# A fused adaLN attention and mixture-of-experts layer: the pooled-value product stacked into one single-pass matmul, new hand-written orders, and filler matmuls ahead of the first loop body

## Chip, cores and metric

The kernel runs on 1 NeuronCore of one Trainium2 chip. The metric is the device time of one execution in microseconds (us); lower is better. The time of the kernel before is the median of 3 runs.

## What is computed

A transformer layer with modulation, on x of 16 batches x 256 positions x 256 channels in float32, cut to what matters:

```python
mod = (silu(c) @ wmod).reshape(16, 6, 1, 256)         # sa, ca, ga, sb, cb, gb; ga, gb kept away from 0
h = layernorm(x) * (1 + ca) + sa
# attention: 16 heads, 4 key heads, 64 wide (32 plain + 32 rotary)
# the first 128 keys are averaged in 2 blocks of 64, the last 128 keys stay: 130 keys
scores = q_sem @ k_sem2.T / sqrt(32) + q_geo @ k_geo2.T / sqrt(32)
probs = softmax(where(k_pos <= pos, scores * exp(logit_scale), -1e9))
x = x + ga * (probs @ v2) @ Wo
h = layernorm(x) * (1 + cb) + sb
# feed-forward: router of 128 experts, top 4, each a mixture of 8 shared bases of 128
basis = silu(h @ w_gate) * (h @ w_up)                  # 8 bases, and a shared expert of 256
mixed = sum over the 4 experts of coeff * (mix[expert] @ basis)
x = x + gb * (mixed @ w_down + shared(h))
```

With 256 positions only the last 128 queries of a batch need full attention (130 keys: 128 of their own and 2 pooled). The first 128 queries see at most two pooled keys, so their attention output is one of three rows per batch.

## The kernel before, in words

There are 16 batches and 32 feed-forward tiles of 128 positions. A float32 product is made of three single-pass products of high and low halves (`mm3`, L520 to L522): high x high, low x high, high x low. ScalarE (ACT) copies a PSUM result to its rounded high half, VectorE (DVE) subtracts that to get the low half, TensorE (PE) multiplies. So nearly every step is a relay PE, ACT, DVE, PE, tied by semaphores, and each engine executes its own list in the order in which `build` writes it.

The program has four parts. The **preface** loads and splits the weights and computes modulation and the first-128-query rows; it ends with `project(0)`, `keys_T(0)`, `queries_T(0)` and `project_v(0)`. The **opening** is batch 0's attention together with the rows of the first queries (`z_...` steps) and the front of batch 1. The **body** handles one batch: `body(b, back, front)` holds the attention of batch b (`back`), the projections of batch b+1 (`front`), and the feed-forward of tiles m0 = 2b-3, m1 = 2b-2 and m2 = 2b-1. Body 1 is written out, bodies 2 to 14 are a hardware loop, and bodies 15, 16 and 17 are the same function with parts left out: they are the **end**.

The steps that the prediction speaks of, by name and line:
- `scores(b, g)` (L687 mask, then mm3) for 8 pairs of heads; `maxima` (DVE L1536) and `exps` (ACT L1075) follow each; `inverse_sums` (DVE L1542) starts `normalise` on GpSimd (POOL L454 for the two pooled columns, L456 for the other 128), on which `probs_T` (PE L703) waits.
- `project(b+1)` and `project_v(b+1)`; `rotate_k`, `rotate_q` (DVE L1267 to L1269); `keys_and_queries` on POOL (L446, L448); `keys_T`, `queries_T` (PE L668, L676).
- `f_norm(n)` (DVE L1573 to L1578, with a power on POOL, L461 and L463, in its middle) feeds `f_features(n)` (PE L739); `f_chunk(n, u, k)` is one of five 128x512 column blocks of gate and up (6 matmuls on PE, tanh on ACT L1112, L1620 and L1633 on DVE); `mix_sum` adds them up on POOL (L471 to L477); `f_inner_T` (PE L750, L752), `f_down` and `f_add` (DVE L1647, L1649) end the tile; `f_coefT` (PE L777) waits for `f_add` of two tiles earlier, since both use one PSUM bank, and `f_weights` (PE L781) follows.
- the pooled keys' values. Per batch a 32x256 matrix of (pooled value x Wo) rows is loaded to `vwb`, and after `pooled_T` (PE L718) turns the 32 pooled probabilities and ACT L1090 copies them, `project_out(b)` starts with one plain float32 product and goes on with 8 mm3:

```python
pe.matmul(ps[:, AO, 0:D], ppT[:], vwb[:], start=True, stop=False)
for j in range(8):
    ins = mm3(ps[:, AO, 0:D], oT_h[:, j, :], oT_l[:, j, :], wo_h[:, j, :], wo_l[:, j, :],
              False, j == 7)
```

`add_attention(b)` (DVE L1562, L1564) then closes the batch, and SyncE, which waits for it, loads the next batch's rows.

## Time and profile before

| | before |
|---|---|
| median of 3 runs | 753.0 us (752.73 to 753.54) |
| the profiled execution: its time | 752.56 us |
| its span, first to last instruction | 750.7 us |
| PE busy, matmuls | 690.9 us (92%), 3990 instructions |
| DVE busy | 584.1 us (78%) |
| ACT busy | 376.5 us (50%) |
| POOL busy | 247.3 us (33%) |
| mean granted TensorE clock | 0.932 of 2.4 GHz |
| HBM read and written | 18.79 MB and 4.80 MB |

The profile is one execution on the chip. A busy PE is not PE at its peak, because matmuls overlap: the spacing of their starts tells what one costs. The granted clock is 1.00 (2.4 GHz) or 0.50 (1.2 GHz) at any moment; a fraction is a mean over a stretch. An idle time is shown with the instruction that ended it. DMA moves little after the first 80 us.

### The profile page before, as it was taken

To read this page: it belongs to the slowest core of one execution; us is meant where nothing else is said; L and a number is where in the kernel's file an instruction comes from. 1 tells how busy PE (TensorE), PEld (TensorE's weight loads), DVE (VectorE), ACT (ScalarE), POOL (GpSimd) and SP (SyncE) were. 2 spreads that over 40 slices of the span, in tenths; PEclk is the share of its full clock that TensorE was granted. 3 is DMA by queue.
4 is the path that set the end of the run, shared out by engine and by line. 5 is a ranking of instruction groups with operands and counts; after the bars stand their busy time and mean duration, and the time that the engine had idled before them with its cause. 6 is when DMAs were issued, how large, how long until landed. Compare 5 with 4: busy or idle time off the path is not lost.

```text
span 750.7 us, 14161 instructions
## 1 busy us (share of the span) xinstructions
PE 690.9 (92%) x3990; PEld 563.3 (75%) x3990; DVE 584.1 (78%) x1824; ACT 376.5 (50%) x1249; POOL 247.3 (33%) x327
## 2 busy tenths in 40 slices
PE   3999649789999999999999999999999999998976
PEld 0448536778888888888888888888888888886755
DVE  5659584478888888888888888888888888886764
ACT  1653235355555555555555555555555555554321
POOL 1547403032323242424242424242424242422212
PEclk9655858999999999999999999999999999999998
DMA  7514100200010101000101010100000001010001
GB/s 234 178 49 121 59 0 15 56 2 17 8 31 7 30 7 30 7 30 7 30 7 30 7 30 7 30 7 30 7 30 7 30 7 30 7 31 7 15 9 27
DMA packets 23317, 23.86 MB, mean 32 GB/s; under 512 B 2736, under 2 KB 20928, under 8 KB 23232
## 3 DMA queue, kind: packets, MB, share of 16 engines
q1 hardware_dynamic: 23296, 23.60, 10.9%
q8 instruction: 10, 0.16, 0.1%
q14 instruction: 11, 0.09, 0.0%
HBM read 18.79 MB, written 4.80 MB: 31 GB/s over the span
## 4 chain that ended last, share of the span: by engine, by line
PE 73%; DVE 14%; issue 6%; ACT 4%; DMA 1%; DVEq 1%; POOL 1%; SPq 0%; POOLq 0%
PE ps L520 19%; PE ps L522 18%; PE ps L521 18%; PE ps L703 3%; PE ps L553 2%; PE ps L554 2%; DVE x L1649 2%; PE ps L676 2%; PE ps L687 2%; DVE both L1620 2%; DMA both<-in_L_wmod_dram 1%; PE ps L725 1%; ACT probs L1075 1%; DVE nmax L1536 1%; DVE updf L1647 1%
## 5 line engine op out<-in xcount | busy, mean ns | idle before, releaser
L520 PE MATMUL ps<-wgu_h,fh 128*128 128x512 f32 x320 | 133.8, 418 | 0.0
L521 PE MATMUL ps<-wgu_l,fh 128*128 128x512 f32 x320 | 127.7, 399 | 0.0
L522 PE MATMUL ps<-wgu_h,fl 128*128 128x512 f32 x320 | 127.6, 399 | 0.0
L1075 ACT ACTIVATE probs<-ps,nmax 128x130 f32<-128x130 f32 x256 | 91.3, 375 | 38.1 <-DVE nmax L1536 38.0
L1633 DVE SCALAR_TENSOR_TENSOR prod<-both,w,ps 128x128 f32<-128x128 f32 x256 | 77.6, 345 | 9.9
L474 POOL TENSOR_TENSOR both<-both,prod 128x256 f32<-128x256 f32 x64 | 47.9, 748 | 109.5 <-DVE prod L1633 107.2
L1112 ACT ACTIVATE both<-ps 128x256 f32<-128x256 f32 x160 | 61.7, 386 | 43.7 <-PE ps L522 43.3
L522 PEld LDWEIGHTS ps<-wgu_h,fl 128*128 128x128 f32 x320 | 61.1, 191 | 15.2
L1620 DVE SCALAR_TENSOR_TENSOR both<-both,ps 128x256 f32<-128x256 f32 x160 | 65.9, 412 | 6.3 <-ACT both L1112 6.2
L520 PEld LDWEIGHTS ps<-wgu_h,fh 128*128 128x128 f32 x320 | 61.3, 192 | 8.7 <-DVE prod L1633 0.4
L521 PEld LDWEIGHTS ps<-wgu_l,fh 128*128 128x128 f32 x320 | 61.6, 193 | 7.8
L456 POOL TENSOR_TENSOR probs<-probs,rinv 128x1024 f32<-128x1024 f32 x32 | 60.9, 1903 | 0.0
L454 POOL TENSOR_TENSOR pp<-probs,rinv 128x16 f32<-128x16 f32 x32 | 7.2, 224 | 162.9 <-DVE rinv L1542 162.9
L1081 ACT CAST pT_h<-ps 128x512 fp32r<-128x512 f32 x64 | 38.0, 594 | 33.5 <-PE ps L703 33.1
L1075 ACT ACTIVATION_READ_ACCUMULATOR probs<-ps,nmax 128x1 f32 x256 | 54.3, 212 | 0.0
L1536 DVE TENSOR_REDUCE nmax<-ps 128x2 f32<-128x260 f32 x128 | 48.9, 414 | 4.0 <-PE ps L522 3.9
L471 POOL TENSOR_TENSOR both<-prod 128x256 f32<-128x256 f32 x32 | 25.7, 804 | 78.7 <-DVE prod L1633 78.7
L687 PE MATMUL ps<-mask,id 128*128 128x260 bf16 x128 | 36.8, 287 | 14.6 <-ACT probs L1075 11.6
L1546 DVE TENSOR_TENSOR pT_l<-ps,pT_h 128x512 fp32r<-128x512 f32 x64 | 44.1, 689 | 5.7 <-ACT pT_h L1081 4.9
L520 PE MATMUL ps<-kT_h,qT_h 128*128 128x260 f32 x128 | 48.3, 377 | 0.0
L520 PE MATMUL ps<-wqkv_h,hh 128*128 128x256 f32 (+1 forms) x128 | 46.6, 364 | 0.2 <-DVE hl L1499 0.2
L521 PE MATMUL ps<-wqkv_l,hh 128*128 128x256 f32 (+1 forms) x128 | 44.0, 344 | 0.0
(291 smaller groups left out, 1955.1 us busy)
## 6 DMA issues: line engine op xcount, KB each, us to landing
x<-in_L_attn_x_dram SPq DMA_DIRECT2D x4, 1024.0 KB, 7.6
out_dram<-x SPq DMA_DIRECT2D x32, 128.0 KB, 1.7
gate_a<-gates SPq DMA_DIRECT2D x16, 128.0 KB, 3.0
gate_f<-gates SPq DMA_DIRECT2D x16, 128.0 KB, 3.3
both<-in_L_wmod_dram SPq DMA_DIRECT2D x3, 512.0 KB, 6.7
both<-in_L_attn_Wo_dram SPq DMA_DIRECT2D x4, 256.0 KB, 3.8
both<-in_L_ffn_w_gate_dram SPq DMA_DIRECT2D x2, 512.0 KB, 3.7
both<-in_L_ffn_w_up_dram SPq DMA_DIRECT2D x2, 512.0 KB, 3.7
```

The lines of the kernel that those rows point to most:

```text
L456: gp.tensor_tensor(probs[:, 8 * t:8 * t + 8, 0:P], probs[:, 8 * t:8 * t + 8, 0:P], scale.to_broadcast([P, 8, P]), ALU.mult).then_inc(S["p_ ...
L474: gp.tensor_tensor(acc, acc, prod[:, k - 1, :], ALU.add).then_inc(S["mix_sum"], 1)
L520: pe.matmul(out_, lh, rh, start=start, stop=False, **kw)
L521: pe.matmul(out_, lh, rl, start=False, stop=False, **kw)
L522: return pe.matmul(out_, ll, rh, start=False, stop=stop, **kw)
L687: pe.matmul(o, id16[:], mask16[:], start=True, stop=False)
L1075: ins = act.activation(probs[:, h, :], ps[:, A0 + g % 3, NK * s:NK * s + NK], ACT.Exp, bias=nmax[:, h:h + 1], accum_out=psums[:, h:h + 1])
L1112: act.activation(th[(k + u) % 2], ps[:, FR + (k + u) % 2, 0:256], ACT.Tanh, scale=0.5).then_inc(S["th_ready"], 1)
L1536: ve.tensor_reduce(nmax[:, 2 * g:2 * g + 2], ps[:, A0 + g % 3, 0:2 * NK].rearrange("p (s k) -> p s k", k=NK), X, ALU.max, negate=True).the ...
L1546: ve.tensor_tensor(pT_l[:, s, :], ps[:, A3, :], pT_h[:, s, :].bitcast(F32), ALU.subtract).then_inc(S["pT_lo"], 1)
L1620: ve.scalar_tensor_tensor(act_g[r], th[r], 1.0, bank[:, 0:256], ALU.add, ALU.mult).then_inc(S["ag_ready"], 1)
L1633: ins = ve.scalar_tensor_tensor(prod[:, k - 1, P * i:P * i + P], act_g[r][:, P * i:P * i + P], w8[u][:, 2 * (k - 1) + i:2 * (k - 1) + i + ...
```

## The change

1. **Pooled product.** The pooled probabilities are written three times side by side (`pp` becomes 128 x 96), so one transposition gives 96 rows. ACT copies all 96 rounded to `ppT`; DVE then subtracts on rows 64 to 95 only, so the rows are high, high, low. The value rows are loaded three times as well (`vw_in`, 96 x 256, by a broadcast DMA) and ACT copies them rounded to `vw_r`; POOL subtracts on rows 0 to 31, so the rows are low, high, high. One single-pass product with 96 rows then sums high x low, high x high and low x high. POOL writes `pp` with two small instructions instead of one per half batch. New waits of `project_out`: `ppT_lo` (DVE) and `vw_lo` (POOL).
2. `add_attention` multiplies in PSUM and adds from PSUM; before it went through `upd`.
3. **Orders.** The opening has new lists on PE, ACT and DVE. In the body, DVE's last steps of a batch (`add_first`, `f_coefficients`, `f_add`, `f_chunk` 3 and 4, `add_attention`) and ACT's (`f_tanh` 3 and 4, `f_coefT`) stand at the head of the next body, and steps trade places on all engines. Bodies 1 and 2 are written out, the loop has bodies 3 to 14, and the end is a list of its own, `closing()`, on PE, ACT, DVE and POOL.
4. **Fillers.** `keep_busy(n)` issues n single-pass 128x512 products into PSUM bank 7 that nobody reads, with no wait: 8 before `project(0)`, 12 after it, 12 before `keys_T(0)`, 30 before the opening.

```diff
+        vw_r = sb("vw_r", [3 * NP * H, D], F32R)
+        pp = sb("pp", [P, 3 * NP * H])
+        ppT = sb("ppT", [3 * NP * H, P], F32R)
+        vw_in = upd[0:3 * NP * H, 0, :]
...
-                sp.dma_start(vwb[:], vw_dram[b].rearrange("k h n -> (k h) n")).then_inc(S["vw_ld"], 16)
+                sp.dma_start(vw_in, vw_dram[b].rearrange("(a k) h n -> a (k h) n", a=1).to_broadcast([3, NP * H, D])
+                             ).then_inc(S["vw_ld"], 16)
...
-                gp.tensor_tensor(pp[:, :, 8 * t:8 * t + 8].rearrange("p k h -> p h k"),
-                                 probs[:, 8 * t:8 * t + 8, P:NK], scale.to_broadcast([P, 8, NP]), ALU.mult)
+                for k in range(NP):
+                    gp.tensor_tensor(pp[:].rearrange("p (c k h) -> p c k h", c=3, k=NP)[:, :, k, 8 * t:8 * t + 8],
+                                     probs[:, 8 * t:8 * t + 8, P + k].unsqueeze(1).to_broadcast([P, 3, 8]),
+                                     rinv[:, 8 * t:8 * t + 8].unsqueeze(1).to_broadcast([P, 3, 8]), ALU.mult)
...
+            def pooled_values(b):
+                r = slice(0, NP * H)
+                gp.wait_ge(S["vw_hi"], b + 1)
+                gp.tensor_tensor(vw_r[r], vw_in[r], vw_r[r].bitcast(F32), ALU.subtract).then_inc(S["vw_lo"], 1)
...
-                pe.wait_ge(S["ppT_ready"], b + 1)
-                pe.wait_ge(S["vw_ld"], 16 * b + 16)
-                pe.matmul(ps[:, AO, 0:D], ppT[:], vwb[:], start=True, stop=False)
+                pe.wait_ge(S["ppT_lo"], b + 1)
+                pe.wait_ge(S["vw_lo"], b + 1)
+                pe.matmul(ps[:, AO, 0:D], ppT[:], vw_r[:], start=True, stop=False)
...
+            def keep_busy(n):
+                for _ in range(n):
+                    pe.matmul(ps[:, 7, :], wqkv_h[:, 0, 0:P], wqkv_h[:, 0, 0:512], start=True, stop=True)
...
+            keep_busy(8)
             pe.wait_ge(S["z_v_copied"], 1)
             project(0)
+            keep_busy(12)
             pe.wait_ge(S["a_kp"], 1)
...
+            keep_busy(12)
             keys_T(0)
             queries_T(0)
             project_v(0)
+            keep_busy(30)
...
-            opening(0)
+            opening()
             pe.wait_ge(S["piece_lo"], len(SPLIT))
             body(1, True, True)
-            with pe.Fori(2, B - 1) as b:
+            body(2, True, True)
+            with pe.Fori(3, B - 1) as b:
                 body(b, True, True)
-            body(B - 1, True, False)
-            body(B, False, False)
-            body(B + 1, False, False)
+            closing()
...
+            def pooled_values(b):
+                act.wait_ge(S["vw_ld"], 16 * b + 16)
+                act.copy(vw_r[:], vw_in).then_inc(S["vw_hi"], 1)
...
+            def pooled(b):
+                r = slice(2 * NP * H, 3 * NP * H)
+                ve.wait_ge(S["ppT_hi"], b + 1)
+                ve.tensor_tensor(ppT[r], ps[r, AO, 256:384], ppT[r].bitcast(F32), ALU.subtract
+                                 ).then_inc(S["ppT_lo"], 1)
...
-                ve.tensor_tensor(upd[:, 0, :], ps[:, AO, 0:D], gate_a[:], ALU.mult).then_inc(S["upd_ready"], 1)
+                ve.tensor_tensor(ps[:, AO, 0:D], ps[:, AO, 0:D], gate_a[:], ALU.mult).then_inc(S["upd_ready"], 1)
                 ve.wait_ge(S["upd_ready"], b + 1)
-                ve.tensor_tensor(x[:, 2 * b + 1, :], x[:, 2 * b + 1, :], upd[:, 0, :], ALU.add
+                ve.tensor_tensor(x[:, 2 * b + 1, :], x[:, 2 * b + 1, :], ps[:, AO, 0:D], ALU.add
```

What the order lists do is shown at three places. **PE, in the loop body between `project(b+1)` and the chunk of tile m1** (L777 and L821 are `f_coefT`, L703 and L748 `probs_T(b, 1, 0)`, L781 and L825 `f_weights`, L668 and L713 `keys_T`). Before:

```order
L777 MATMUL ps<-tab,coef 128x128
L520 MATMUL ps<-pT_h,v_h 128x512
L521 MATMUL ps<-pT_l,v_h 128x512
L522 MATMUL ps<-pT_h,v_l 128x512
L710 REGISTER_ALU
```

and now:

```order
L565 MATMUL ps<-pT_h,v_h 128x512
L566 MATMUL ps<-pT_l,v_h 128x512
L567 MATMUL ps<-pT_h,v_l 128x512
L821 MATMUL ps<-tab,coef 128x128
L748 MATMUL ps<-tab,probs 128x128 x4
L713 MATMUL ps<-tab,early 128x128 x2
L829 REGISTER_ALU
```

`f_coefT` went from ahead of `values(b, 0)` to behind it, and `keys_T` moved up, from behind the first chunk of m1 to straight behind `probs_T`; `f_weights` went behind that chunk.

**DVE, in the loop body, around `f_norm` of tile m2** (BN_STATS to L1578 or L1771; `w_0` is `f_weights`, `kT_l` is `split_k`, `oT_l` `split_out`, `pT_l` `split_probs`). Before:

```order
L1612 TENSOR_SCALAR w_0<-ps,den 128x8
L1550 REGISTER_ALU
L1551 TENSOR_TENSOR oT_l<-ps,oT_h 128x512
L1545 REGISTER_ALU
L1546 TENSOR_TENSOR pT_l<-ps,pT_h 128x512
L1573 ISA
L1573 BN_STATS bst<-x 128x6
L1260 COPY beat<-beat 128x1
L1575 BN_AGGR mv<-bst 128x2
L1578 TENSOR_SCALAR both<-x,mv,rs 128x256
L1521 TENSOR_TENSOR kT_l<-ps,kT_h 64x2x128 x2
```

and now:

```order
L1707 TENSOR_TENSOR kT_l<-ps,kT_h 64x2x128 x2
L1710 REGISTER_ALU
L1710 TENSOR_SCALAR kT_h<-kpz_h 128x4x2
L1711 REGISTER_ALU
L1711 TENSOR_SCALAR kT_l<-kpz_l 128x4x2
L1805 TENSOR_SCALAR w_0<-ps,den 128x8
L1766 ISA
L1766 BN_STATS bst<-x 128x6
L1446 COPY beat<-beat 128x1
L1768 BN_AGGR mv<-bst 128x2
L1771 TENSOR_SCALAR both<-x,mv,rs 128x256
```

`split_k` and `f_weights` now come between `split_probs(b, 1, 0)` and `f_norm`.

**DVE, in the loop body, behind `f_coefficients` of tile m1** (`updf` and the `x` row are `f_add`, `rinv` is `inverse_sums`). Now:

```order
L1799 RECIPROCAL den<-den 128x1
L1839 ISA
L1840 TENSOR_TENSOR updf<-ps,gate_f 128x256
L1842 ISA
L1842 TENSOR_TENSOR x<-x,updf 128x256
L1728 RECIPROCAL rinv<-psums 128x8
L1731 REGISTER_ALU
L1732 TENSOR_TENSOR pT_l<-ps,pT_h 128x512
```

Before, `inverse_sums` came straight behind `f_coefficients`, and `f_add` behind two chunks and a `split_probs`.

## Rows read from the trace of the kernel before

**Rows 1.** Windows view: engines' busy us, granted clock (PEclk), DMA share, GB/s.
```profile
core 0: us, PE busy (x) PEld busy (x) DVE busy (x) ACT busy (x) POOL busy (x), PEclk, DMA share, GB/s
23.40:74.60 51.20, 48.75 (x180) 32.30 (x179) 37.41 (x82) 26.24 (x50) 30.07 (x25) 0.50 0.32 97
105.30:118.90 13.60, 10.45 (x57) 8.09 (x58) 7.60 (x21) 7.55 (x35) 2.08 (x2) 0.50 0.01 1
211.56:662.49 450.93, 446.01 (x2749) 376.92 (x2749) 385.24 (x1225) 251.64 (x876) 153.73 (x216) 1.00 0.06 18
662.49:699.69 37.20, 33.56 (x195) 27.80 (x194) 26.60 (x88) 17.14 (x63) 11.13 (x16) 0.95 0.08 19
699.69:750.70 51.01, 39.05 (x190) 30.66 (x189) 30.33 (x98) 11.33 (x32) 11.82 (x19) 0.90 0.08 19
```

**Rows 2.** Timeline of PE around the pooled product of one loop body.
```profile
436.79 0.28 PE L522 MATMUL ps<-wd_h,mT_l 128*128 128x256 f32 x1
437.00 0.69 PE L725 MATMUL ps<-vwb,ppT 32*128 32x256 f32 x2
437.63 0.39 PE L520 MATMUL ps<-wo_h,oT_h 128*128 128x256 f32 x1
437.85 0.28 PE L521 MATMUL ps<-wo_l,oT_h 128*128 128x256 f32 x1
```

**Rows 3.** Timeline of PE: the two holes of a loop body.
```profile
405.61 0.39 PE L521 MATMUL ps<-wgu_l,fh 128*128 128x512 f32 x1
405.84 0.40 PE L522 MATMUL ps<-wgu_h,fl 128*128 128x512 f32 x1
406.33 0.28 PE L687 MATMUL ps<-mask,id 128*128 128x260 bf16 x1
...
422.30 0.39 PE L522 MATMUL ps<-wqkv_h,hl 128*128 128x512 f32 x1
422.99 0.30 PE L777 MATMUL ps<-tab,coef 128*128 128x128 f32 x1 [0.31 <-DVE x L1649]
```

**Rows 4.** Timeline of DVE in that body, from `f_add` to `f_norm` and `split_k`.
```profile
421.85 0.99 DVE L1649 TENSOR_TENSOR x<-x,updf 128x256 f32 x1 [0.17 <-DVE updf L1647]
...
426.57 0.42 DVE L1573 BATCH_NORM_STATS2 bst<-x 128x6 f32 x1
...
428.20 0.41 DVE L1578 TENSOR_SCALAR both<-x,mv,rs 128x256 f32 x1 [0.93 <-POOL rs L463]
428.53 0.85 DVE L1521 TENSOR_TENSOR kT_l<-ps,kT_h 64x256 fp32r<-64x256 f32 x2
```

**Rows 5.** Timeline of PE: `f_features` of that tile.
```profile
429.48 0.38 PE L739 MATMUL ps<-tab,both 128*128 128x128 f32 x2
```

**Rows 6.** Groups by line, whole span: busy us, mean ns of one.
```profile
L454 POOL TENSOR_TENSOR pp<-probs,rinv 128x16 f32<-128x16 f32 x32 | 7.2, 224 | 162.9 <-DVE rinv L1542 162.9
L435 POOL TENSOR_TENSOR both<-both,lsc 128x512 f32<-128x512 f32 x4 | 4.1, 1044 | 0.0
```

**Rows 7.** Timeline of PE from `project(0)` into the opening.
```profile
82.16 0.63 PE L521 MATMUL ps<-wqkv_l,hh 128*128 128x512 f32 x1
82.58 0.63 PE L522 MATMUL ps<-wqkv_h,hl 128*128 128x512 f32 x1
...
90.77 0.44 PE L668 MATMUL ps<-tab,early 128*128 128x128 f32 x2 [3.00 <-POOL early L446]
92.43 1.97 PE L676 MATMUL ps<-tab,early 128*128 128x128 f32 x8 [1.22 <-POOL early L448]
...
107.03 0.40 PE L687 MATMUL ps<-mask,id 128*128 128x260 bf16 x1 [6.67 <-ACT probs L1075]
```

**Rows 8.** Timeline of DVE there: who ended its wait for the last weights.
```profile
90.34 0.92 DVE L1267 TENSOR_TENSOR both<-prod,tab 16x512 f32<-16x512 f32 x1 [2.25 <-POOL wgu_l L440]
```

**Rows 9.** Timeline of PE in the end, the longest idle time and the last.
```profile
684.84 0.30 PE L777 MATMUL ps<-tab,coef 128*128 128x128 f32 x1 [3.07 <-DVE x L1649]
...
746.09 0.39 PE L520 MATMUL ps<-wd_h,mT_h 128*128 128x256 f32 x1 [1.16 <-DVE mT_l L1640]
```

568 lines of the change are left out of this document (406 added, 162 removed).

## Prediction

> **What bounds the kernel now.** I read the windows first, by stage [rows 1]. In the loop, from 211.56 to 662.49 us, twelve passes take 450.93 us, 37.58 each, and PE shows 446.01 us busy at a granted clock of 1.00. PE sets the pace there. DVE, the next engine, is busy 385.24 of these 450.93 us (85%), so it has some 5 us to spare per pass, but PE often waits for one particular DVE step. The two windows of the end are different: 37.20 us with 33.56 busy, then 51.01 with only 39.05 busy and a mean clock of 0.90. There PE waits. The stretch before the first body is different again: from 105.30 to 118.90 PE is busy 10.45 of 13.60 us at clock 0.50, that is at 1.2 GHz. So a change can win in three ways: less PE work per pass, fewer holes, more time at 2.4 GHz. After the windows I read PE's timeline for holes, then DVE's timeline for who makes them.
>
> **Pooled product.** The plain float32 product starts at 437.00 and the next matmul at 437.63, and that one's successor comes 0.22 later [rows 2]; the single-pass 256-column matmuls in front are 0.12 apart (436.79 is the last of nine). So the old product holds PE for 0.63 us plus 0.10 of a slow successor, the new one for 0.12, perhaps with that same 0.10. The gain is 0.51 to 0.61, I take 0.55; 16 batches give **8.8 us**. The transposition of 96 columns instead of 32 has as many moving columns and costs nothing more. The Trainium skill, page FP8 and Floating Point Precision, section TensorE Precision Notes, says that true FP32 takes 4 passes through the array. By it the old product would be four times 0.12, the gain 0.36 per batch and 5.8 us in all; the measured 0.63 is more than four passes, and the measurement decides.
>
> The new waits cost nothing as long as their chain is early. Behind `pooled_T` come 1.2 us of `f_down` on PE (436.79 is its last matmul). In that time ACT copies (0.24 in this trace) and DVE subtracts a 32x128 block, about 0.28 like its 128x128 steps; both engines reach the step before PE does, with some 0.2 us left. ACT's copy of the value rows (0.4) and POOL's subtraction (0.5 to 0.8) lie ahead of that, in time in which neither is needed; the rows are loaded a batch earlier. If this cover is gone, each late tenth costs 1.6 us in all. POOL's pp step takes 224 ns [rows 6]; four of them instead of two per batch make the probabilities 0.2 us later in each half, against a reserve of over 1 us.
>
> **Loop order.** A pass has two holes on PE. `scores(b, 3)` starts 0.49 behind a chunk's last matmul whose own spacing is 0.23: a hole of 0.26. `f_coefT` starts 0.69 behind the last matmul of `project`: 0.46, of which 0.31 show as idle, released by `f_add` on DVE [rows 3]. Both should close: `add_attention` is followed at once by `maxima(b, 0)` (`normed` moved ahead of it), and `f_coefT` stands 1.4 us later while `f_add` stands earlier. That is 0.72 per pass. But a new hole opens. Before, `f_norm` of m2 starts at 426.57 and ends at 428.61 [rows 4], and PE wants it at 429.48 [rows 5]: 0.87 us to spare. Now `split_k` (0.85, and two small copies, 1.1 together) and `f_weights` (0.2) stand ahead of it, and `split_k` waits another 0.2 for ACT: 1.5 us later, while the work on PE between the same points stays the same. PE waits 0.63. I take 0.65; net 0.07 per pass, **0.9 us** over the 13 passes of b = 2 to 14. Bounds: the new hole does not form, 0.72 x 13 = 9.4 gained; all three holes stand, 0.65 x 13 = 8.5 lost.
>
> Another thing the order moves: `f_add` now stands ahead of `inverse_sums`, which makes the second half's `normalise` on POOL 1.3 us later, and `keys_T` is wanted right behind `probs_T`. By the durations POOL is ready 0.1 us before PE asks. So this is tight, and late by nothing in my sum.
>
> **End.** The first window, 37.20 us, has no projections of a next batch. A loop pass without these (18 + 6 matmuls, ten transpositions of rotated q and k, two of features: 5.5 us) and without its holes would take 37.58 - 5.5 - 0.7 = 31.4. So 5.8 us are lost there, 3.07 of them in one wait of `f_coefT` for `f_add` [rows 9]. `closing()` puts that `f_add` ahead of a chunk and `f_coefT` behind `values`; I give it back 3.3. In the second window 51.01 - 39.05 = 12 us are idle. The last stretch cannot go: the tile's sum, its transposition and low half (the last wait ends at 746.09 [rows 9]), the final product, the addition and the store, some 7 us with its own idle. That leaves 5 us of holes and up to 5 us of half clock (0.90 mean is a fifth of 51 us at half speed). The new list starts tile 30's and 31's `f_norm` under chunks of the tile before, and I walked it with the durations of this trace: DVE, at 1.05 us per chunk, still makes PE wait four times for about 0.5. I give back 6.6 of 10. Together **9.9 us**; bounds 4 and 14.
>
> **Opening and fillers.** 62 fillers of 512 columns cost 0.23 each at full clock (405.61 to 405.84 [rows 3]) and 0.43 at half clock (82.16 to 82.58 [rows 7]): 14 to 27 us on PE. They stand in front of waits: idle times of 3.00, 1.22 and 6.67 us [rows 7], and the `scores` of the last gap need not start before DVE has a moment for them, ten us later. So most are hidden. The first eight are not: they stand ahead of `project(0)`, which feeds ACT and then POOL's last weight split, and DVE waits for that split until 90.34 [rows 8]. If the clock stays at 0.50 there as now, `project(0)` and the chain behind it are 1.6 us late; if it is held at 1.00, not at all. On the other side the new list has the z steps 1 us earlier and spreads the small `z_vw` products between scores, about 2 us. Body 1 keeps its waits. I take **1.5 us** gained; bounds -2 and, with the clock of 105 to 119 us doubled, +6.
>
> **Sum.** 8.8 + 0.9 + 9.9 + 1.5 = 21.1 us against the profiled execution's own 752.56 gives 731.5; the median of the runs is 0.4 us above it, so 732, which I round down to 731 because the small DVE savings (the addition from PSUM, for one) are costed at nothing.
>
> **Rivals.**
> 1. *The new hole does not form.* DVE has 5 us to spare per pass and may run ahead. For it: the 0.99 us `f_add` [rows 4] may shorten when POOL is idle. Then the loop gives 9.4 instead of 0.9 and the end 2 more: 721. Chance 0.22.
> 2. *The fillers pay in full.* The window from 105.30 runs at 2.4 GHz, 10.45 us of half-speed work become 6 [rows 1], and the rest of the opening follows: 3 us more than I take, 728. Against it: from 23.40 to 74.60 PE was busy 48.75 of 51.20 us, and the clock stayed at 0.50 [rows 1], so being busy alone does not raise it, and a long wait still lies between the fillers and the body. [...] Chance 0.12.
> 3. *The order gives nothing back.* The hole in front of `f_features` is 1.2 instead of 0.65, since `f_add` still meets POOL at 0.99 and pushes DVE on, and the end returns half. 2.2 + 1.7 + 5 = 9: 744. The Trainium skill, page SBUF — State Buffer, section SBUF: two separate sides, has DVE and GpSimd exclude each other on a shared port when DVE reads two SBUF inputs; the 0.99 agrees. Chance 0.17.
> 4. *Slower: POOL becomes the releaser.* The new pp step has broadcast inputs and a strided output. At 224 ns it is free. At the 1044 ns of another broadcast multiplication [rows 6] it adds 1.9 us to each half; the second half has 0.1 to spare, since `keys_T` now asks early, and the first about 1.1, so 2.0 us or more per pass, 26 over 13 passes: 757. It decides from about 0.85 us per step. Chance 0.05.
> 5. *Fillers cost and the rest cancels*, within 0.2% of before: chance 0.04.
>
> **How the numbers follow.** My forecast has 0.40, the rivals 0.22, 0.12, 0.17, 0.05 and 0.04. A measurement of this kernel tells 0.2% (1.5 us) from no change. Faster by more: 0.91; within: 0.04; slower: 0.05. The range goes from 716 (rival 1 with the opening's upper bound) to 744 (rival 3); it leaves out rivals 4 and 5 and a tenth on the sides.
>
> **What would show it.** PE's pooled product should be one matmul about 0.12 before the next. The spacing of the pooled products in the loop should be near 36.95 us (now 37.58): 36.3 would be rival 1, 37.4 rival 3. A wait of `f_features` for `f_norm` should appear, and those of `f_coefT` vanish from the list of waits. From the last pooled product to the end it should be some 41 us (now 51). If POOL shows the pp step above 0.8 us, or if `keys_T` waits for POOL in every pass, rival 4 is at work. The first body's pooled product should come 1 to 3 us earlier than now. The forecast is wrong if a pass stays at 37.5 or if DVE, not PE, is found without gaps.

## The result, and the profile after

The changed kernel took 751.17 us in the median of 20 runs (741.01 to 753.92), the kernel before 752.98 in 20 runs beside them (745.46 to 753.95). The ratio is 0.9941 with a 95% interval of 0.9914 to 0.9967; it counts only fast runs, which leaves out the 7 of the changed kernel's 20 that lie over 1.5% above its fastest, and none of the kernel before. With all 20 of each the means are 749.79 and 752.58 us, a ratio of 0.9963. The kernel is faster, but by 0.4 to 0.6% where 2.9% was forecast, and 751.17 lies outside the range of 716 to 744.

The profiled execution took 749.2 us with a span of 747.4, against 752.56 and 750.7. It is 2 us faster than the median run. Its windows, cut like those of [rows 1]: the preface, the clock's fall in the opening, the loop of twelve passes, batch 15, and the rest:

```profile
core 0: us, PE busy (x) PEld busy (x) DVE busy (x) ACT busy (x) POOL busy (x), PEclk, DMA share, GB/s
23.40:74.60 51.20, 46.56 (x183) 31.30 (x182) 37.62 (x83) 26.19 (x50) 29.96 (x25) 0.57 0.31 97
107.20:117.40 10.20, 8.45 (x45) 6.25 (x45) 6.52 (x19) 6.04 (x27) 2.29 (x3) 0.50 0.00 1
213.61:669.96 456.35, 444.17 (x2736) 378.67 (x2737) 387.76 (x1237) 257.00 (x889) 164.92 (x252) 1.00 0.08 20
669.96:702.01 32.05, 31.48 (x192) 26.20 (x193) 27.05 (x90) 17.82 (x65) 12.34 (x19) 1.00 0.08 25
702.01:747.40 45.39, 35.61 (x190) 28.42 (x188) 31.34 (x101) 11.41 (x32) 11.86 (x19) 0.94 0.08 21
```

Against [rows 1] three stretches tell the whole story. The first pooled product comes at 139.73 (before 138.14) and the third at 213.61 (before 211.50): 2.1 us lost by then. The twelve passes take 456.35 in place of 450.93, 38.03 each in place of 37.58: 5.4 lost, with 1.8 us less of PE's busy time in them. Batch 15 takes 32.05 in place of 37.20 and the rest 45.39 in place of 51.01: 10.8 gained. Together -3.3 us, as the spans have it. So the end gave nearly what was forecast, and the loop, which was to give 0.62 us per pass, lost 0.45.

PE around the pooled product, to be held against [rows 2]:

```profile
441.28 0.28 PE L567 MATMUL ps<-wd_h,mT_l 128*128 128x256 f32 x1
441.76 0.35 PE L769 MATMUL ps<-vw_r,ppT 96*128 96x256 f32 x1 [0.20 <-issue]
441.95 0.28 PE L565 MATMUL ps<-wo_h,oT_h 128*128 128x256 f32 x1
442.07 0.28 PE L566 MATMUL ps<-wo_l,oT_h 128*128 128x256 f32 x1
```

The product is now 0.19 ahead of the next matmul, whose successor comes 0.12 later: 0.31 in place of 0.63 + 0.22 = 0.85, so PE saves 0.54. But 0.48 lie between 441.28 and 441.76, where 0.12 would be usual: a new hole of 0.36. The others of that pass, against [rows 3] and [rows 5]:

```profile
434.05 0.44 PE L783 MATMUL ps<-tab,both 128*128 128x128 f32 x2 [0.40 <-DVE both L1771]
...
444.80 0.27 PE L821 MATMUL ps<-tab,coef 128*128 128x128 f32 x1
445.22 0.28 PE L732 MATMUL ps<-mask,id 128*128 128x260 bf16 x1
...
448.04 0.40 PE L567 MATMUL ps<-wgu_h,fl 128*128 128x512 f32 x1
448.72 0.28 PE L732 MATMUL ps<-mask,id 128*128 128x260 bf16 x1 [0.28 <-ACT probs L1195]
```

`f_features(m2)` (L783) waits for DVE, the hole that was forecast: the spacing in front of it is 0.66 more than its predecessors need. `scores(b, 0)` starts 0.31 late behind `f_coefT` (L821), and `scores(b, 3)` 0.44 late. The four holes sum to 1.77 us a pass where two made 0.72 before, and 1.77 - 0.72 - 0.54 = 0.51 is near the 0.45 that a pass lost. This is bookkeeping on PE, though. It doesn't say why holes appear wherever one is closed.

The chain of work that ended last, on the profile's page, hints at it. Before, and after:

```profile
PE 73%; DVE 14%; issue 6%; ACT 4%; DMA 1%; DVEq 1%; POOL 1%; SPq 0%; POOLq 0%
```

```profile
PE 53%; DVE 26%; issue 8%; ACT 6%; DMA 3%; POOL 2%; DVEq 2%; SPq 0%; POOLq 0%
```

DVE's share nearly doubles while its busy time went from 584.1 to 590.2 us. The piece of DVE's timeline to look at runs from the rotation of a new batch's q and k (L1453 and the lines behind it, released by `project(b + 1)` through ACT) to the first maximum (L1722) of the next pass. Three ends of it, and two steps between, of the changed kernel:

```profile
389.68 0.69 DVE L1453 TENSOR_TENSOR early<-ps,tab 128x512 f32<-128x512 f32 x1 [0.45 <-ACT early L1175]
...
401.65 0.88 DVE L1783 COPY take<-top 128x4 f32<-128x4 f32 x1
...
403.34 0.29 DVE L1745 TENSOR_TENSOR ppT<-ps,ppT 32x128 fp32r<-32x128 f32 x1
...
409.36 0.42 DVE L1722 TENSOR_REDUCE nmax<-ps 128x2 f32<-128x260 f32 x1
...
427.72 0.69 DVE L1453 TENSOR_TENSOR early<-ps,tab 128x512 f32<-128x512 f32 x1 [0.45 <-ACT early L1175]
```

and of the kernel before:

```profile
385.79 0.69 DVE L1267 TENSOR_TENSOR early<-ps,tab 128x512 f32<-128x512 f32 x1
...
405.01 0.76 DVE L1536 TENSOR_REDUCE nmax<-ps 128x2 f32<-128x260 f32 x2
...
423.34 0.69 DVE L1267 TENSOR_TENSOR early<-ps,tab 128x512 f32<-128x512 f32 x1
```

From rotation to first maximum: 19.68 us after, 19.22 before. From first maximum to the next rotation: 18.36 after, 18.33 before. The pass grew by what this **DVE stretch** grew; what lies behind it is called the **rest** below. The stretch before, and after, in the windows view (its columns as above):

```profile
385.79:405.01 19.22, 19.22 (x126) 16.63 (x125) 16.46 (x50) 8.18 (x22) 5.78 (x10) 1.00 0.07 20
```

```profile
389.68:409.36 19.68, 18.95 (x125) 16.31 (x124) 17.38 (x51) 8.72 (x23) 7.12 (x11) 1.00 0.04 11
```

Before, PE shows no idle time in the stretch, and DVE, busy 16.46 us, waits in it for ACT (0.27) and for PE, just ahead of the maximum:

```profile
403.29 0.42 DVE L1562 TENSOR_TENSOR upd<-ps,gate_a 128x256 f32<-128x256 f32 x1 [0.45 <-PE ps L522]
```

After, DVE is busy 17.38 us, over 40 steps one behind the other, and behind the first of them it waits neither for PE nor for ACT; the one long wait is 0.93 inside `f_norm`, for POOL. Three steps in it are new or longer: DVE's third of `ppT` takes 0.32 with its gap, a small copy of `split_k` (`kT_h`) 0.36 instead of 0.17, and `take`, a copy of 4 columns, 0.88, where it took 0.17 before. At the moment of `take` POOL is at work:

```profile
401.08 0.72 POOL L472 TENSOR_TENSOR vw_r<-upd,vw_r 32x256 fp32r<-32x256 f32 x1 [5.57 <-ACT vw_r L1214]
401.77 0.72 POOL L486 TENSOR_TENSOR both<-prod 128x256 f32<-128x256 f32 x1
```

These 1.22 us are partly made up by 0.46 less idle time and by the addition of `add_attention`, which takes 0.34 from PSUM instead of 0.61. That leaves 0.49, and the stretch grew by 0.46.

### The profile page after: what moved, and what is told of

It is laid out like the page before. It is cut to its first block, busy times and chain, and to the rows that moved or that the text cites. A ratio compares the mean times of both kernels' runs of the same rounds, so it can differ in the third digit from the quotient of the medians.

```text
span 747.4 us, 14238 instructions
## 1 busy us (share of the span) xinstructions
PE 690.8 (92%) x4036; PEld 568.8 (76%) x4036; DVE 590.2 (79%) x1840; ACT 383.5 (51%) x1265; POOL 262.7 (35%) x375
## 4 chain that ended last, share of the span: by engine, by line
PE 53%; DVE 26%; issue 8%; ACT 6%; DMA 3%; POOL 2%; DVEq 2%; SPq 0%; POOLq 0%
PE ps L565 14%; PE ps L567 14%; PE ps L566 14%; DVE prod L1826 3%; PE ps L748 3%; DVE both L1813 3%; DVE qT_l L1716 2%; PE ps L598 2%; ACT probs L1195 2%; PE ps L732 2%; PE ps L599 2%; DVE take L1783 1%; DVE pT_l L1732 1%; ACT kT_h L1182 1%; POOL rs L478 1%
## 5 line engine op out<-in xcount | busy, mean ns | idle before, releaser
L1236 ACT ACTIVATE both<-ps 128x256 f32<-128x256 f32 x160 | 58.5, 382 | 53.2 <-PE ps L567 53.1
L489 POOL TENSOR_TENSOR both<-both,prod 128x256 f32<-128x256 f32 x64 | 47.1, 736 | 91.6 <-DVE prod L1826 90.5
L462 POOL TENSOR_TENSOR pp<-probs,rinv 128x24 f32<-128x24 f32 x64 | 14.3, 244 | 170.7 <-DVE rinv L1728 170.7
L1722 DVE TENSOR_REDUCE nmax<-ps 128x2 f32<-128x260 f32 x128 | 50.6, 416 | 3.1 <-PE ps L567 3.0
L1201 ACT CAST pT_h<-ps 128x512 fp32r<-128x512 f32 x64 | 37.5, 586 | 18.1 <-PE ps L748 17.2
L565 PE MATMUL ps<-wqkv_h,hh 128*128 128x256 f32 (+1 forms) x128 | 44.5, 348 | 0.0
L567 PE MATMUL ps<-wqkv_h,hl 128*128 128x256 f32 (+1 forms) x128 | 42.9, 335 | 0.0
```

The costliest lines, as they stand in the source:

```text
L489: gp.tensor_tensor(acc, acc, prod[:, k - 1, :], ALU.add).then_inc(S["mix_sum"], 1)
L565: pe.matmul(out_, lh, rh, start=start, stop=False, **kw)
L567: return pe.matmul(out_, ll, rh, start=False, stop=stop, **kw)
L1236: act.activation(th[(k + u) % 2], ps[:, FR + (k + u) % 2, 0:256], ACT.Tanh, scale=0.5).then_inc(S["th_ready"], 1)
L1722: ve.tensor_reduce(nmax[:, 2 * g:2 * g + 2], ps[:, A0 + g % 3, 0:2 * NK].rearrange("p (s k) -> p s k", k=NK), X, ALU.max, negate=True).the ...
```

## Experiments

The theory: DVE's stretch from rotation to first maximum sets the period, and PE's savings inside it can't show. The rival: PE's holes are terms by themselves, and each can be closed. "Per pass" is the spacing of the pooled products in the loop, from each kernel's own profile. Each ratio is to the kernel before, run beside it on the same chip, where its median was 752.76 to 753.15 us every time. The experiments ran on four chips, so small differences between their times say little; the pass and its parts, which repeat within one execution, say more.

### Undoing the orders

e1 and e2 put the loop body of before back on all four engines, e2 with the new end:

```diff
                     mix_sum(m0, 1, 3)
+                    mix_sum(m0, 1, 4)
                 if front:
                     keys_and_queries(b + 1)
-                if real(m0):
-                    mix_sum(m0, 1, 4)
...
                 if back:
                     pooled(b)
+                    add_first(b)
...
-            closing()
+            body(B - 1, True, False)
+            body(B, False, False)
+            body(B + 1, False, False)
```

(the last part in e1 alone).

> The changed kernel with the loop body and the end of before on all four engines; kept are the stacked pooled product, the opening's order and the fillers. Theory A (the pooled product gives its 0.55 us in the old order and it is the new loop order that costs 1.0 us per pass): pooled products 37.0 us apart in the loop, 745 to 746 us. Theory B (the pooled product itself brings a wait for the low third of ppT or for the low part of vw that eats it): 37.4 to 37.6 us apart, 750 to 753 us.

> The changed kernel with the loop body of before on all four engines, but with the written-out end (at its start the six DVE steps and three ScalarE steps that the old body has already done are dropped). Theory A (end and loop are separate, the end gives about 10 us whatever the body before it): loop 37.0 us apart, end as in the changed kernel, 735 to 737 us. Theory B (the end's gain comes in part from the new body's order, which hands it work that is not yet done): 740 us or more, with the last batch at 34 us or more.

Measured: e1 768.22 us, 1.0195 of before (1.0174 to 1.0217), **38.28 us per pass**, batch 15 in 37.6. e2 754.30 us (747.86 to 757.53), 1.0008 (0.9972 to 1.0044), 38.28 per pass, batch 15 in 32.8. Both theories missed in both runs (e2's time is in theory B, but batch 15 isn't at 34 us or more): put into the old loop like this, the stacked product costs 0.7 us per pass. DVE waits for ACT's copy of `ppT` ahead of `add_first` (e1):

```profile
408.63 0.29 DVE L1757 TENSOR_TENSOR ppT<-ps,ppT 32x128 fp32r<-32x128 f32 x1 [0.69 <-ACT ppT L1216]
```

and behind that all of DVE's list is later, so that the fourth scores wait 1.16 us for ACT and the maxima. The new end is worth 12.4 us behind this body as well, in the profiled spans (767.4 to 755.0), of which batch 15 has 4.8.

### No fillers

```diff
-            keep_busy(8)
-            keep_busy(12)
-            keep_busy(12)
-            keep_busy(30)
```

> The changed kernel without its 62 filler products. Theory A (fillers hold the clock from 91.6 to 107 us at no gain, since the stretch waits on other engines, and cost TensorE up to 1.6 us in front of the first scores): 747 to 749 us. Theory B (they pay): 751 to 753 us. In either case nothing changes behind 145 us.

Measured, near theory A: 749.59 us (747.89 to 751.17), 0.9959 (0.9925 to 0.9992), 1.6 below the changed kernel's median, 38.02 per pass. The means are only 0.5 apart (749.79 and 749.31) and the two intervals overlap, so this pair doesn't settle what fillers cost. With fillers the first scores start at 102.41 instead of 96.60, and the fourth at 108.95 instead of 107.33 (changed kernel, then e3):

```profile
108.95 0.40 PE L732 MATMUL ps<-mask,id 128*128 128x260 bf16 x1 [4.92 <-ACT probs L1195]
```

```profile
107.33 0.40 PE L732 MATMUL ps<-mask,id 128*128 128x260 bf16 x1 [7.92 <-ACT probs L1191]
```

In these two executions the kernel with fillers was nevertheless the earlier one at the first pooled product (139.73 against 140.34) and at the third (213.61 against 215.35). The granted clock says why, and also that this was luck: 12 profiled kernels (the changed one, e1, e2, e4 to e7, e9 to e11, e15, e16) have the same opening and the same fillers, and in all of them the clock fell to 0.50 some 2 us ahead of the fourth scores, but it stayed there for different times. From 104 to 140 us, the changed kernel and e4:

```profile
104.00:140.00 36.00, 27.57 (x172) 20.69 (x172) 19.57 (x50) 18.20 (x67) 7.04 (x9) 0.86 0.11 21
```

```profile
104.00:140.00 36.00, 31.07 (x172) 23.30 (x171) 18.57 (x51) 17.30 (x63) 6.31 (x8) 0.72 0.10 15
```

A mean of 0.86 is 10 us at half clock, 0.72 is 20. Four of the 12 have a mean of 0.84 or 0.86 and their first pooled product at 139.73 to 142.14, eight have 0.72 and 143.40 to 145.20. In the six kernels with this opening and no fillers it lies between 138.14 and 143.26. So the changed kernel's own profile shows a lucky opening: without it the first pooled product came later with fillers than without. 5 of its 20 runs took under 746 us and none of e3's 7, but the kernel before, which has no fillers, had one such run in 20 here and three in 20 beside e3.

### Single steps of the new body

e4 moves `f_norm(m2)` ahead of `split_k` and `f_weights` on DVE; e5 moves ACT's copy of `vw_r` ahead of `f_tanh(m1, 0, 2)`; e6 is e5 with DVE's order `f_norm`, `f_weights`, `split_k`.

```diff
+                if real(m2):
+                    f_norm(m2, b - 1, 1)
                 if front:
                     split_k(b + 1)
                 if real(m1):
                     f_weights(m1, 0)
-                if real(m2):
-                    f_norm(m2, b - 1, 1)
```

> The changed kernel with DVE's f_norm(m2) ahead of split_k and f_weights, as before. Theory A (the 0.65 us hole in front of f_features(m2) is a term of the pass by itself): the hole closes, 37.4 to 37.6 us per pass, 741 to 743 us. Theory B (DVE is late by the whole, so keys, the split of h or the pooled product wait instead): 37.9 to 38.1 us per pass, 748 to 750 us.

> The changed kernel with one ScalarE copy moved in the loop body: pooled_values(b) (vw_r) between f_tanh(m1, 0, 1) and f_tanh(m1, 0, 2), some 8 us earlier. Theory A (vw_r's POOL subtraction, at 401.08 in the changed kernel, pushes POOL's mix sum to 401.77, which makes DVE's 4-column take run 0.88 us in place of 0.17; DVE's third of ppT, f_add and the maxima of the next pass are late by that): take at 0.17 us, the 0.36 us hole in front of the pooled product and most of the 0.44 us in front of the fourth scores gone, 37.4 to 37.6 us per pass, 741 to 744 us. Theory B (take is slow for a cause of its own, or the holes come from elsewhere): 37.9 to 38.1 us per pass, 748 to 750 us.

> The kernel of e5_vw_early with DVE's order f_norm(m2), f_weights(m1), split_k. Theory A (in e4_norm_first the features waited for f_weights, which stood behind split_k, since both use the one PSUM bank; with f_weights ahead of split_k the hole closes): 0.5 to 0.7 us per pass less than e5_vw_early, 36.8 to 37.0 us, 734 to 738 us. Theory B (DVE has no slack and the hole moves to the keys' low part or the tanh chunks): as e5_vw_early within 0.1 us per pass.

Measured: e4 756.11 us, 1.0043 (1.0008 to 1.0077), 38.28 per pass. e5 753.24 us, 1.0009 (0.9979 to 1.0038), 38.28. e6 754.94 us, 0.9991 (0.9934 to 1.0047), 38.24. Theory A missed three times, and e4 and e5 came out above theory B too. In e4 the scaling did start earlier, but `f_features` then waited for `f_weights` behind `split_k`, which share a bank. The stretch grew to 19.94 us although DVE had less to do in it: with `f_norm` close behind `split_probs`, DVE waited 1.48 us for POOL's `rs` instead of 0.93 (at 400.63), and `take` ran 0.95. e6 has that wait of 1.47 too. (The ratio of e6's and the kernel before's medians is 1.0024; the one above rests on five of its ten runs.) In e5 `take` was back at 0.17, and the collision had moved to the scaling in `f_norm`, for POOL now did `vw_r` right behind its `rs`:

```profile
440.65 0.81 DVE L1773 TENSOR_SCALAR both<-x,mv,rs 128x256 f32 x1 [0.93 <-POOL rs L478]
```

```profile
440.59 0.72 POOL L472 TENSOR_TENSOR vw_r<-upd,vw_r 32x256 fp32r<-32x256 f32 x1
```

(on DVE and on POOL of e5). It takes 0.81 instead of 0.41. In e5, moving the POOL operation moved the collision, since it stayed beside the stretch.

### The old loop, with the new steps where they delay nobody

e7 is e2 with ACT's `vw_r` behind `split_k` and DVE's third of `ppT` behind `add_first`. e9 is e7 with POOL's subtraction given to DVE, inside `f_norm(m2)`'s wait for POOL; e10 does that in the new body, with `f_weights` in the same wait and ACT's `vw_r` early as in e5. The edit of e9:

```diff
-            def f_norm(n, f, u):
+            def f_norm(n, f, u, meanwhile=()):
...
                 ve.bn_aggr(mv[:], bst[:]).then_inc(S["f_var"], 1)
+                for step in meanwhile:
+                    step()
                 ve.wait_ge(S["f_rs"], n + 1)
...
-                    f_norm(m2, b - 1, 1)
+                    f_norm(m2, b - 1, 1, (lambda: pooled_values(b),))
```

> The kernel of e2_old_loop_new_end (the loop body of before, the new end) with ScalarE's vw_r right behind split_k, and DVE's third of ppT behind add_first. Theory A (the stacked product is worth its 0.55 us once its two feeding steps stand where they delay nobody): 37.0 us per pass against 38.28, 735 to 740 us. Theory B (the steps it adds to DVE, ScalarE and POOL cost as much as it saves wherever they stand): 37.5 to 37.7 us per pass, 744 to 748 us.

> The kernel of e7_old_loop_fixed with vw_r's subtraction moved in the loop from POOL to DVE, into the 0.93 us in which f_norm(m2) waits for POOL's rs. Theory A (what the stacked product cost in the old loop is the collision of POOL's subtraction with DVE's SBUF-only operations: the scaling of f_norm ran 0.95 us in place of 0.42 there, mod_a 0.45 in place of 0.21): these back to 0.42 and 0.21, 37.0 to 37.2 us per pass in place of 37.6, 3 to 7 us less than e7. Theory B (it is DVE's third of ppT and the wait chain, not the collision): 37.5 to 37.7 us per pass, as e7.

> The changed kernel's loop with vw_r's copy early on ScalarE, and with DVE's f_weights(m1) and vw_r's subtraction both put into f_norm(m2)'s wait for POOL, ahead of the scaling, split_k behind. Theory A (collision, and the late scaling in front of f_features(m2)): take 0.17 us, scaling 0.42 us, the holes in front of f_features(m2) and of values(b, 1) gone, 37.0 to 37.3 us per pass. Theory B (the period is set by a ring that these don't touch, since three different orders gave 38.24 to 38.29): 38.0 to 38.3 us per pass.

Measured: e7 746.78 us, 0.9920 (0.9885 to 0.9955), 37.61 per pass. e9 743.94 us, 0.9864 (0.9800 to 0.9927), 37.45. e10 750.85 us, 0.9977 (0.9940 to 1.0014), 37.91. e7 has the pass of before with 0.54 us less PE work in it, as its theory B had it. Its stretch shows where the saving went: DVE's waits of before for ACT (0.27) and PE (0.45) are gone, and in their place stand DVE's third of `ppT` (0.32) and a scaling that ran beside POOL's `vw_r` for 0.95 instead of 0.41:

```profile
395.94 0.95 DVE L1774 TENSOR_SCALAR both<-x,mv,rs 128x256 f32 x1 [0.93 <-POOL rs L478]
```

So e7 doesn't show that less PE work is worth nothing by itself; it shows that the new steps put 0.86 us onto DVE's path, where the two waits had held 0.72. e9 gave 0.16 of the 0.4 to 0.6 expected, because DVE's subtraction waited for ACT's copy. In e10 `take` and the scaling are short again and the holes are smaller, but the pass is only 0.12 below the changed kernel's, between the theories and nearer to B.

### Lengthening DVE inside and outside the stretch

These two runs decide. One unread 128x256 operation more in the changed kernel's body, behind `split_out(b, 1)` in e15, ahead of `f_top4(m1)` in e16:

```diff
+                ve.tensor_tensor(updf[:].rearrange("p (a n) -> p a n", a=2), ident.unsqueeze(1).to_broadcast([P, 2, P]),
+                                 ident.unsqueeze(1).to_broadcast([P, 2, P]), ALU.add)
```

> The changed kernel with one more DVE operation in each body (128x256, 0.42 us by the like of it), whose result nobody reads, behind split_out(b, 1), inside the stretch from pT_l(1, 0) to the first maximum. Theory A (that stretch sets the period): 38.4 to 38.5 us per pass in place of 38.03. Theory B (TensorE's own work and its waits elsewhere set it): 38.0 to 38.1 us.

> The changed kernel with the same extra DVE operation ahead of f_top4(m1), where DVE waits 0.48 us for TensorE. Theory A: within 0.1 us of 38.03 us per pass. Theory B (DVE is the bound everywhere): 38.4 us.

Measured, one run each: **e15 38.89 us per pass (761.31 us), e16 38.03 (750.75 us)**. Outside, the step is free (the spacing of single passes varies by 0.05). Inside, it cost more than its 0.42, since it met both of POOL's operations (DVE and POOL of e15, then the step in e16):

```profile
445.29 1.65 DVE L2054 TENSOR_TENSOR updf<-tab 128x256 f32<-128x256 f32 x1
...
447.38 0.17 DVE L1783 COPY take<-top 128x4 f32<-128x4 f32 x1
```

```profile
445.24 0.73 POOL L472 TENSOR_TENSOR vw_r<-upd,vw_r 32x256 fp32r<-32x256 f32 x1 [5.57 <-ACT vw_r L1214]
445.93 0.72 POOL L486 TENSOR_TENSOR both<-prod 128x256 f32<-128x256 f32 x1
```

```profile
421.71 0.41 DVE L2013 TENSOR_TENSOR updf<-tab 128x256 f32<-128x256 f32 x1
```

The extra step moved the next one by 1.58 (445.29 to 446.87), and `take` behind it is 0.71 shorter, POOL having finished: 0.87 net, and the pass grew by 0.86.

### Taking work out of the stretch

e11 is e10 with `add_first(b-1)` and `add_attention(b-1)` behind `maxima(b, 2)`; e12 is e11 without fillers. e13 puts `add_first` there and `add_attention` into `f_norm(m1)`'s wait for POOL, and pT_l of (1, 1) ahead of `split_k`, without fillers; e17 is e13 with `split_k` back in front. e14 is e9 without fillers and with the same exchange of pT_l and `split_k`.

```diff
-                if looped(b - 1):
-                    add_first(b - 1)
...
-                if looped(b - 1):
-                    add_attention(b - 1)
...
                     maxima(b, 2)
+                if looped(b - 1):
+                    add_first(b - 1)
                 if real(m1):
-                    f_norm(m1, b - 1, 0)
+                    f_norm(m1, b - 1, 0, (lambda: add_attention(b - 1),) if looped(b - 1) else ())
```

(e13 and e17; `add_first` there signals a semaphore of its own, for which `f_norm(m1)` waits in place of `x_mid`.)

> The kernel of e10_norm_filled with add_first(b-1) and add_attention(b-1) moved on DVE from in front of maxima(b, 0) to behind maxima(b, 2), so that 1.7 us less stand between the chunks and the first maximum. Theory A (the fourth scores' 0.44 us wait on ScalarE is DVE's chain from the pass before): that hole closes, 0.3 to 0.5 us per pass less than e10. Theory B (it moves to another wait): within 0.1 us of e10's pass.

> The kernel of e11_adds_late without the fillers. Theory A (fillers cost 1 to 2 us in most runs and save 5 to 8 in the few in which the clock never falls behind 91 us): the runs lie within 3.5 us of each other, and the median is 0 to 2 us below that of e11. Theory B: the spread of the runs has another cause and stays at 10 us.

> The kernel of e10_norm_filled without fillers, with add_first(b-1) behind maxima(b, 2), add_attention(b-1) inside f_norm(m1)'s wait for POOL, and pT_l of (1, 1) ahead of split_k. Theory A (the pass is set by DVE's stretch from pT_l(1, 0) to the first maximum, in which it never waits for TensorE; two of its steps now run in waits outside that stretch): 36.7 to 37.0 us per pass, 734 to 738 us. Theory B (the stretch isn't the bound, holes only move): 37.7 to 38.1 us per pass, 745 to 750 us.

> The kernel of e13_adds_spread (new loop body, no fillers) with split_k back ahead of pT_l of (1, 1) on DVE. Theory A (DVE's stretch sets the period; in e13 it had to wait 0.34 us for ScalarE's pT_h, which split_k would have covered): 37.3 to 37.4 us per pass in place of 37.67, 3 to 5 us less than e13. Theory B (the order of these two steps doesn't matter to the period): 37.6 to 37.7 us.

> The kernel of e9_old_dve_low without fillers, and with pT_l of (1, 1) ahead of split_k on DVE. Theory A (DVE's stretch is the bound: the hole in front of values(b, 1) closes, but the one in front of the fourth scores grows by as much): 37.3 to 37.5 us per pass, as e9; median 740 to 743 us, since the fillers cost some 2 us in most runs. Theory B (each hole is a term by itself): 37.0 us per pass, 735 to 737 us.

Measured: e11 754.66 us, 1.0020 (0.9990 to 1.0051), 38.13 per pass. e12 751.34 us, 0.9983 (0.9962 to 1.0003), 38.12. e13 743.03 us, 0.9859 (0.9796 to 0.9922), 37.67. e17 738.76 us, 0.9820 (0.9802 to 0.9837), 37.22. e14 749.33 us, 0.9964 (0.9923 to 1.0005), 37.97.

None came out as theory A had it but e17, whose pass is 0.1 below it (e13's pass is just below B's 37.7, its time between the two; e12's spread is neither's). In e11 the hole of the fourth scores closed and the stretch fell to 18.06, but now 1.7 us stood ahead of `f_norm(m1)` and the rest of the pass grew to 20.07: there, too, DVE's order counts. With `add_attention` inside a wait the rest is only 19.17 (e17). e14 and e13 show how little slack the stretch has: the exchange looked like the closing of a 0.4 us hole in front of `values(b, 1)`, and e14 closed it, but DVE then waited for ACT's pT_h, which `split_k` had covered:

```profile
433.04 0.69 DVE L1729 TENSOR_TENSOR pT_l<-ps,pT_h 128x512 fp32r<-128x512 f32 x1 [0.46 <-ACT pT_h L1197]
```

That wait of 0.46 us made the pass 0.52 longer (37.97 against e9's 37.45), which neither theory had. e17 undid it in the new body: 0.45 us less per pass than e13, and somewhat more than the 0.34 that was counted on. Fillers: e12 has a median 3.3 us below e11 and the same pass, so they cost some 3 us here (the means are 2.7 apart), but its runs spread by 5.7 us (749.25 to 754.95), almost as e11's 6.3, and the four of e13, which has none, by 9.0 (739.42 to 748.43, at mean clocks of 0.956 and 0.934). The spread isn't the fillers' alone.

### Fillers inside the wait

```diff
                 scores(0, 2)
+                keep_busy(24)
...
-            keep_busy(30)
```

> The changed kernel with the 30 fillers in front of the first scores taken away and 24 put behind the third scores of batch 0, where TensorE waits 4.92 us for ScalarE. Theory A (fillers in front of the scores delay them by some 6 us, of which 1.6 come through to the fourth scores, and the clock then falls in the 4.92 us wait all the same; in the wait they cost nothing and hold it): fourth scores at 107.3 or earlier, clock 1.0 from 91 to 125 us, 743 to 746 us. Theory B (the clock is no matter of these waits alone and falls anyway): 748 to 750 us.

Measured: 751.17 us (741.91 to 753.17), 0.9952 (0.9910 to 0.9993), as with the 30 in front. The clock held to 111 us instead of 107, then fell all the same, with PE busy without a break in the window that follows:

```profile
88.00:111.00 23.00, 16.88 (x106) 14.12 (x105) 19.78 (x42) 4.80 (x17) 4.83 (x5) 1.00 0.00 1
112.00:124.00 12.00, 12.00 (x57) 8.01 (x56) 3.79 (x10) 7.52 (x31) 3.84 (x6) 0.50 0.09 13
```

TensorE still waited 3.65 us in front of the fourth scores, at 109.45, so the 24 fillers didn't cover the wait. What keeps the mean clock up in the runs of 741 us (0.969, against 0.951 in the profiled execution) stays open: no profiled execution of these two kernels was one of them.

### The best version

e18 is e9 (old body, stacked product, new end) without fillers, with three moves: ACT's `vw_r` ahead of `f_tanh(m1, 0, 1)`, ACT's `ppT` ahead of `f_tanh(m1, 0, 3)`, and the two additions of the batch before in the next body, as in e17.

```diff
+                if back:
+                    pooled_values(b)
                 if real(m1):
                     f_tanh(m1, 0, 1)
...
+                if back:
+                    pooled(b)
                 if real(m1):
                     f_tanh(m1, 0, 3)
-                if back:
-                    pooled(b)
```

> The kernel of e9_old_dve_low (loop body of before, stacked product, DVE doing vw_r's low part, new end) without fillers, with vw_r's copy on ScalarE ahead of f_tanh(m1, 0, 1), so that DVE's subtraction no longer waits for it (0.35 us), with ppT's copy ahead of f_tanh(m1, 0, 3), and with add_first and add_attention of the batch before in the next body (behind maxima(b, 2), and inside f_norm(m1)'s wait for POOL), which takes 1.3 us out of DVE's stretch. Theory A: the period falls until TensorE's own 36.3 us are nearly reached, 36.5 to 36.9 us per pass, 731 to 735 us. Theory B (another wait of the same size stands right behind): 37.2 to 37.4 us per pass, 739 to 742 us.

Measured, as theory A had it: **731.64 us (730.78 to 734.05), 0.9725 of before (0.9708 to 0.9742)**, 36.74 per pass. This beats both kernels, by 21 us and by 19.5. Its loop (212.56 to 652.92), its stretch, now 17.80 us with one wait of 0.72 in it, and the one wait that is left on PE:

```profile
212.56:652.92 440.36, 437.97 (x2739) 376.10 (x2737) 390.53 (x1249) 255.87 (x889) 160.88 (x240) 1.00 0.07 21
```

```profile
382.62 0.69 DVE L1450 TENSOR_TENSOR early<-ps,tab 128x512 f32<-128x512 f32 x1 [0.60 <-ACT early L1171]
...
400.42 0.75 DVE L1719 TENSOR_REDUCE nmax<-ps 128x2 f32<-128x260 f32 x2
...
419.36 0.69 DVE L1450 TENSOR_TENSOR early<-ps,tab 128x512 f32<-128x512 f32 x1 [0.61 <-ACT early L1171]
...
422.71 0.38 DVE L1762 TENSOR_TENSOR vw_r<-upd,vw_r 32x256 fp32r<-32x256 f32 x1
423.81 0.41 DVE L1776 TENSOR_SCALAR both<-x,mv,rs 128x256 f32 x1 [0.72 <-POOL rs L478]
```

```profile
404.36 0.44 PE L780 MATMUL ps<-tab,both 128*128 128x128 f32 x2 [0.22 <-DVE both L1776]
```

DVE is busy 89% of the loop, a larger share than in any other version, and the loop is the fastest: which steps stand in which waits counts, not DVE's total. Which of e18's moves gave how much wasn't tried one by one.

The periods by their two parts, rotation to first maximum and first maximum to rotation (means of passes, once they have settled; they repeat within some 0.05 us):

| run | stretch | rest | per pass |
|---|---|---|---|
| before | 19.24 | 18.33 | 37.57 |
| changed kernel | 19.68 | 18.36 | 38.03 |
| e1, e2 (old body, new steps) | 19.94 | 18.34 | 38.28 |
| e4, e5 | 19.94 | 18.33 | 38.28 |
| e7 | 19.27 | 18.34 | 37.61 |
| e9 | 19.11 | 18.34 | 37.45 |
| e14 (exchange, DVE waits 0.46) | 19.64 | 18.34 | 37.97 |
| e10 | 19.56 | 18.34 | 37.91 |
| e15 (step inside) | 20.55 | 18.34 | 38.89 |
| e16 (step outside) | 19.69 | 18.36 | 38.03 |
| e11 (adds behind maxima) | 18.06 | 20.07 | 38.13 |
| e17 | 18.04 | 19.17 | 37.22 |
| e18 | 17.80 | 18.94 | 36.74 |

All those that leave the additions ahead of the first maximum have the same rest, 18.33 to 18.36 us, whether the order is the old or the new one, while their stretches differ by up to 1.4. e6, which isn't in the table, has 19.92 and 18.33.

## Why the prediction was wrong, point by point

**What bounds the kernel: this is the step that failed.** "PE sets the pace there", with DVE given "some 5 us to spare per pass", was read from busy shares. The idle time is real, 65.7 us in twelve passes or 5.5 per pass, but half of it lies in the rest, and of the 2.8 in the stretch 0.93 is a wait for POOL inside `f_norm` and 1.1 lies in gaps too short to be listed as waits. Beyond these, DVE had only its waits for ACT and PE to give up, 0.27 and 0.45 us. The two paths to the first maximum, PE's and DVE's, were thus equal within some 0.7 us, and the change took 0.54 off PE's and put more onto DVE's. So the loop's holes were taken for terms that can be subtracted one by one, and they were what was left over between two paths of almost the same length. That DVE's stretch sets the pass of the changed kernel is shown by e15 and e16. For the kernel before it is not: there PE had no idle time in the stretch and DVE waited for it, and that DVE's path was the next, by tenths, is read from these waits and from e7.

**Pooled product.** 8.8 us: on PE the size was right (0.54 against 0.55), in the period it was worth nothing as built. "The new waits cost nothing as long as their chain is early" was half the question; the three feeding steps on DVE, ACT and POOL were costed for being ready in time, not for what they push back on their own engines: 0.32 us of DVE in every stretch, and POOL's 0.72 us beside DVE's copies. Also the margin of 0.2 us was used up, by `take`, and 0.36 us of hole came. In the opening the new wait cost most. The transposition of batch 0's pooled probabilities comes at 137.12, 0.36 earlier than before, but DVE's third of `ppT` stands behind `v_l`, which waits for ACT until 138.88, and PE waits 2.33 us where it waited 0.39 (after, then before):

```profile
139.73 0.36 PE L769 MATMUL ps<-vw_r,ppT 96*128 96x256 f32 x1 [2.33 <-DVE ppT L1745]
```

```profile
138.14 0.67 PE L725 MATMUL ps<-vwb,ppT 32*128 32x256 f32 x2 [0.39 <-ACT ppT L1090]
```

The saving comes out once the feeding steps stand in waits and other work has left the stretch, most in e18: 36.74 us per pass.

**Loop order.** Forecast 0.07 gained per pass, 0.62 with the product; measured 0.45 lost. The hole in front of `f_features(m2)` was right, 0.66 against 0.65, and so was that the 0.46 at `f_coefT` would go. The hole at `scores(b, 3)` didn't close (0.26, now 0.44), and 0.31 at `scores(b, 0)` was not foreseen. POOL's margin in front of `keys_T` held: no wait there.

**End.** Forecast 9.9, and 0.55 for each of two products, 11.0 in all; measured 10.8, 5.15 in batch 15 (forecast 3.3 and 0.55) and 5.6 behind it (6.6 and 0.55). The terms were off by 1.3 and 1.5 us in opposite directions, so that the sum is this near is partly luck. Part of the gain is the clock: its mean went from 0.95 to 1.00 in batch 15 and from 0.90 to 0.94 behind it. That holes could be added up here because no pass follows that gives the delay back is an argument; no run tests it.

**Opening and fillers.** Forecast 1.5 gained, measured 2.1 lost by the third pooled product, just beyond the lower bound of -2, and three stacked products were to give 1.65 on top. Of the 2.1, 1.9 are the wait of the first pooled product told above, which the sum put at nothing. That most fillers are hidden was too kind: the fourth scores come 1.6 us later with them than without (e3). The clock held from 91.6 to 107.2 us at 1.00, but before, at 0.50, PE was busy there only 6.23 of 15.6 us, so there was little to shorten, and it fell in the 4.9 us wait, as rival 2's counter-argument had it. And the profiled execution had a short stretch at half clock (see e3), so a typical run probably lost more.

**Rivals.** Rival 3, that the order gives nothing back, came nearest (744, chance 0.17); it named the right kind of cause, DVE pushed on by POOL, but put it at `f_add`, where the 0.99 went away. At `take` it came back. Rival 1 (0.22) gave DVE the freedom to run ahead that it doesn't have. (In its sum 2.2 and 1.7 stand for what the prediction's own terms make 8.8 + 0.9 - 7.15 = 2.55 and 1.5, and its pass would be 37.5, not 37.4; it changes little.) POOL's pp step took 244 ns (rival 4 was not at work). The sign was right: faster by over 0.2% had 0.91. Both signs of the prediction's last sentence came: the pass is no shorter than 37.5, and DVE, though not without gaps (2.3 us in a stretch of 19.68), has no wait for PE there. DVE's timeline, of which [rows 4] are a piece, would have shown how little DVE had in hand, had it been laid out to the next maximum.
